# Second attention of a two-block Transformer kernel: row statistics, choice and numbering cut into parts that stand ahead of each tile's addition, and the folded weights split one piece per tile

**Profile.** How to read it: one execution, slowest core, us unless ns; L and a number is a source line. 1 busy time by engine, 2 the same in 40 slices (tenths; PEclk the granted TensorE clock), 3 DMA queues, 4 the chain that set the end, 5 groups by cost and what they waited for, 6 DMA issues and landing times.

```text
span 979.2 us, 16612 instructions
## 1 busy us (share of the span) xinstructions
PE 810.5 (83%) x4534; PEld 695.2 (71%) x4534; DVE 531.9 (54%) x1474; ACT 460.9 (47%) x1301; POOL 424.1 (43%) x398
## 2 busy tenths in 40 slices
PE   3989948999977779869868597668998999999992
PEld 2646617877865768859767597556886888888881
DVE  5758555525563666666666765556332333355352
ACT  1458544555655747746655475334232333333330
POOL 2203546537743658847334166801665222222221
PEclk9899988999996979979988898759999999999997
DMA  8899956877979218109102311151333222246524
GB/s 259 285 302 345 304 197 206 256 220 151 244 174 314 29 61 193 25 11 268 31 1 65 130 50 67 60 166 46 117 119 108 66 66 66 66 153 201 187 87 150
DMA packets 122020, 143.10 MB, mean 146 GB/s; under 512 B 10295, under 2 KB 113516, under 8 KB 120908
## 3 DMA queue, kind: packets, MB, share of 16 engines
q1 hardware_dynamic: 92056, 93.61, 31.6%
q0 software_dynamic: 19856, 38.95, 14.6%
q10 hardware_dynamic: 10022, 9.48, 3.0%
HBM read 71.28 MB, written 70.71 MB: 145 GB/s over the span
## 4 chain that ended last, share of the span: by engine, by line
PE 56%; DVE 12%; issue 10%; POOL 10%; DMA 4%; ACT 4%; DVEq 2%; SPq 1%; ACTq 0%; POOLq 0%
PE psum L654 25%; PE psum L1001 13%; PE psum L941 9%; POOL xs_dram L580 6%; PE psum L923 3%; DVE sm L1865 2%; PE psum L1011 2%; POOL pr L574 2%; PE psum L833 2%; DMA fx<-xs_dram 1%; DMA X<-in_x_dram 1%; PE psum L988 1%; DVE prl L1875 1%; PE psum L933 1%; DVE xstats L1446 1%
## 5 line engine op out<-in xcount | busy, mean ns | idle before, releaser
L600 POOL DMA_INDIRECT yk_dram<-ys,L x71 | 68.2, 960 | 210.4 <-ACT ys L1348 207.4
L1271 ACT ACTIVATE pr<-psum,nmx 128x64 f32<-128x64 f32 x512 | 108.5, 363 | 63.9 <-DVE nmx L1860 63.9
L1936 DVE TENSOR_TENSOR hs<-psum,hs 128x384 f32<-128x384 f32 x71 | 39.7, 559 | 170.3 <-PE psum L1001 142.6
L574 POOL TENSOR_TENSOR pr<-pr,sm 128x1024 f32<-128x1024 f32 x32 | 63.5, 1984 | 123.5 <-DVE sm L1867 123.4
L532 POOL DMA_INDIRECT X<-yl_dram,slots_y x64 | 100.5, 1570 | 36.1 <-issue 15.2
L1001 PE MATMUL psum<-whi,xTh 128*128 x284 | 104.5, 368 | 12.0 <-DVE xTl L1954 12.0
L654 PE MATMUL psum<-w_sb,cz 128*128 x426 | 104.3, 381 | 5.9 <-ACT ys L1348 5.9
L507 POOL DMA_INDIRECT xs_dram<-N,slots x64 | 65.3, 1020 | 96.8 <-DVEq L1619 57.4
L1001 PE MATMUL psum<-whi,xTl 128*128 x284 | 97.4, 343 | 0.0
L1001 PE MATMUL psum<-wlo,xTh 128*128 x284 | 97.2, 342 | 0.0
L941 PE MATMUL psum<-Vh,prh 128*128 128x256 f32 x256 | 48.5, 344 | 57.5 <-DVE prl L1875 57.5
(11 more groups left out here) (312 smaller groups left out, 1883.2 us busy)
## 6 DMA issues: line engine op xcount, KB each, us to landing
fx<-xs_dram SPq DMA_DIRECT2D x80, 130.0 KB, 3.7
xs_dram<-fill SPq DMA_DIRECT2D x4, 2600.0 KB, 19.6
yl_dram<-fy SPq DMA_DIRECT2D x80, 128.0 KB, 3.1
xs<-xs_dram SPq DMA_DIRECT2D x71, 130.0 KB, 2.1
wlo<-in_L_ffn_W_dram SPq DMA_DIRECT2D x4, 1536.0 KB, 9.8
ym<-yk_dram ACTq DMA_DIRECT2D x12, 512.0 KB, 5.2
xs_dram<-cz SPq DMA_DIRECT2D x1, 5200.0 KB, 27.4
xs_dram<-cz SPq DMA_DIRECT2D x8, 650.0 KB, 7.1
```

The costliest lines, as they stand in the source:

```text
L574: po.tensor_tensor(v, v, sm[n % 2][:, :].rearrange("p (a b) -> p a b", b=1).to_broadcast([P, NHEAD, S]), ALU.mult).then_inc(s["a_pn"], 1)
L600: po.indirect_dma_start(YK, bass.IndirectOffsetOnAxis(ap=yid[:, j:j + 1], axis=0), ys[j % YB], None).then_inc(s[f"y_out{j % YB}"], 16)
L1271: last = act(pr[b][:, S * h:S * h + S], bank[2 * b + h // 8][:, S * (h % 8):S * (h % 8) + S], ACT.Exp, bias=nmx[:, h:h + 1])
L1936: tt(hs[j % 2], bank[4 + j % 2][:, 0:H1], hs[j % 2], ALU.mult).then_inc(s["e_hg"], 1)
```

**Old kernel.**

| what | value |
|---|---|
| median of 3 runs | 980.29 us (979.16 to 980.43) |
| profiled execution, its own time | 981.07 us |
| its span in the profile | 979.2 us |
| PE, DVE, ACT, POOL busy | 83%, 54%, 47%, 43% of the span |
| additions of the attention, first and last start | 320.0 and 631.7 us |
| first up-projection matmuls of the experts (L1001) | 648.20 us |
| granted TensorE clock, 600 to 650 us | 0.70 of full speed |
| granted TensorE clock, 700 to 900 us | 1.00 |

**Reference program.**

```python
def _layernorm(x, axis=-1, eps=1e-05):
    m = jnp.mean(x, axis=axis, keepdims=True)
    v = jnp.var(x, axis=axis, keepdims=True)
    return (x - m) / jnp.sqrt(v + eps)
...
    def _L1_xattn_ref(query, key, value, Wq, bq, Wk, bk, Wv, bv, Wo, bo):
        ...
        logits = jnp.einsum('bshd,bShd->bhsS', q, k) / np.sqrt(KEY_SIZE).astype(np.float32)
        weights = jax.nn.softmax(logits, axis=-1)
        attn = jnp.einsum('bhsS,bShd->bshd', weights, v).reshape(b, s, NUM_HEADS * VALUE_SIZE)
        return attn @ Wo + bo

    def _L1_ffn_ref(x, Wr, W1, W2, W3):
        xf = x.reshape(-1, C)
        gate_logits = xf @ Wr
        w, idx = jax.lax.top_k(gate_logits, TOP_K)
        w = jax.nn.softmax(w, axis=-1)
        ...
    # x: (4, 1024, 256), ctx_1024: (4, 64, 256)
    x = x + _L0_xattn_ref(ctx_1024, _layernorm(x, axis=-1), ...)
    x = x + _L0_ffn_ref(_layernorm(x, axis=-1), ...)
    x = x + _L1_xattn_ref(_layernorm(x, axis=-1), ctx_1024, ctx_1024, ...)
    x = x + _L1_ffn_ref(_layernorm(x, axis=-1), L1_ffn_Wr, L1_ffn_W1, L1_ffn_W2, L1_ffn_W3)
```

**Modification.**

`ln_finish`, which made mean and reciprocal root in one run of dependent steps, is cut for the attention's loop into three parts (`ln_open`, two Newton steps, one Newton step with `ln_close`). A function `between(n)` holds one such part, one half of a batch's row statistics, or one part of the choice and the numbering for an iteration; it is called ahead of the wait for the values and the addition. The rows' turn and routing follow a table (`TURNS`) in place of a fixed lag of six tiles, and iterations 17, 22, 23, 32 and 33 turn two. A and V of the next batch are split one piece per tile over eight tiles (A first) in place of two pieces per tile over four; the first values of a batch wait for the last pieces, and the raw A is loaded once its four pieces are used. The first group's scatters start at GpSimd's tile 28 in place of 26, and four, four and eight of the second 16 stand behind the loop, between the norms of the last rows. The memory map of the experts' weights changes (not shown), and the three loads of the second weights are placed around the first loads of rows.

```diff
@@ -64,7 +64,11 @@
 EARLY = FULL // 4 * 4
 SM = SA
 ROWS = NB * T
-LAG = 6
+TURNS = {9 + k: (k,) for k in range(4)} | {14 + k: (4 + k,) for k in range(3)} | {
+    17: (7, 8), 18: (9,), 19: (10,), 20: (11,), 22: (12, 13), 23: (14, 15), 32: (16, 17), 33: (18, 19)}
+LEFT = 20
+RANKED = 26
+CHAINS = (1, 2, 3, 4, 5, 5, 6, 6)
 NHEAD, DH = 16, 64
 PAIRS = NHEAD // 2
 HK = NHEAD * S
...
@@ -392,8 +396,10 @@
                 if b == 1:
                     sp.wait_ge(s["av_ld"], 8)
                 else:
+                    sp.wait_ge(s["av_l"], 8 * (b - 2) + 4)
+                sp.dma_start(araw[:, :, :], AD[b].rearrange("p c (m n) -> p (c m) n", n=512)).then_inc(s["a_in"], 16)
+                if b > 1:
                     sp.wait_ge(s["av_l"], 8 * (b - 1))
-                sp.dma_start(araw[:, :, :], AD[b].rearrange("p c (m n) -> p (c m) n", n=512)).then_inc(s["a_in"], 16)
                 sp.dma_start(vraw, VD[b].rearrange("p (m c) n -> p m (c n)", c=2)).then_inc(s["v_in"], 16)
                 if b == 1:
                     sp.wait_ge(s["consts"], 4)
...
@@ -591,7 +598,7 @@
             def rows_in(m):
 
                 if m % QT == 0:
-                    po.wait_ge(s["n_q"], m // QT + 1)
+                    po.wait_ge(s["n_q"], CHAINS[m // QT])
                 po.tensor_scalar(N[:, m, 0:D], X[:, m, :], rstd[:, m:m + 1], nshift[:, m:m + 1], ALU.mult, ALU.add).then_inc(s["n_r"], 1)
 
             def spread(j):
@@ -606,33 +613,34 @@
             for n in range(TILES):
                 b, r = n // BT, n % BT
                 scale(n)
-                if n + 1 >= LAG:
-                    rows_in(n + 1 - LAG)
-                if b < NB - 1 and 2 <= r < 6:
-                    for v in range(2):
-                        po.wait_ge(s["av_h"], 8 * (b + 1) + 2 * (r - 2) + v + 1)
-                        split_low(1 - b % 2, r - 2, v)
-                for _ in range(1 if 2 <= r < 6 else 3):
+                for m in TURNS.get(n + 1, ()):
+                    rows_in(m)
+                if n >= 2 and (n - 2) // BT < NB - 1:
+                    b, r = (n - 2) // BT, (n - 2) % BT
+                    po.wait_ge(s["av_h"], 8 * (b + 1) + r + 1)
+                    split_low(1 - b % 2, r % 4, r // 4)
+                for _ in range(3 if n < 2 else 2 if n < 8 or n % 2 or n == 16 else 1):
                     if late:
                         b_, k_, t_ = late.pop(0)
                         collect(b_, k_, t_, t_ + 1)
-                if n == TILES - 6:
+                if n == 28:
                     po.wait_ge(s["rout"], LG + 1)
                     po.wait_ge(s["xs_fill"], 16 * YB)
                     scatter(0, 0, 5)
-                if n == TILES - 5:
+                if n == 29:
                     scatter(0, 5, 10)
-                if n == TILES - 4:
+                if n == 30:
                     scatter(0, 10, GM)
-                if n == TILES - 3:
-                    second(0)
-                    scatter(1, 0, 5)
-                if n == TILES - 2:
-                    scatter(1, 5, 10)
-            rows_in(TILES + 1 - LAG)
-            scatter(1, 10, GM)
-            for m in range(TILES + 2 - LAG, TILES):
+            second(0)
+            scatter(1, 0, 4)
+            for m in TURNS[TILES + 1]:
                 rows_in(m)
+            for m in range(LEFT, LEFT + QT):
+                rows_in(m)
+            scatter(1, 4, 8)
+            for m in range(LEFT + QT, TILES):
+                rows_in(m)
+            scatter(1, 8, GM)
 
             for j in range(SA):
                 spread(j)
...
@@ -912,7 +920,7 @@
                     if n == 0:
                         pe.wait_ge(s["av_ld"], 8)
                     elif n % BT == 0:
-                        pe.wait_ge(s["av_l"], n)
+                        pe.wait_ge(s["av_l"], n - 4)
                     pe.wait_ge(s["a_xl"], n + 1)
                     if n >= 2:
                         pe.wait_ge(s["a_ex"], n - 1)
@@ -936,6 +944,8 @@
                 def values(n):
                     k = n // BT % 2
                     pe.wait_ge(s["a_pl"], n + 1)
+                    if n and n % BT == 0:
+                        pe.wait_ge(s["av_l"], n)
                     for i, (a, w) in enumerate(((prh, Vh), (prl, Vh), (prh, Vl))):
                         for c in range(PAIRS):
                             last = nc.tensor.matmul(bank[7][:, 0:D], a[:, c * P:c * P + P], w[k][:, c, :],
@@ -944,39 +954,40 @@
 
                 xpose(0)
                 for n in range(TILES + 2):
-                    m = n - LAG
+                    turned = TURNS.get(n - 1, ())
                     if n >= 2:
                         ppose(n - 2)
                     if n < TILES:
                         logits(n)
-                    if m >= 1:
-                        pe.wait_ge(s["xt_a"], m)
-                    if m == GM + 2:
+                    if turned:
+                        pe.wait_ge(s["xt_a"], turned[-1] + 1)
+                    if n == RANKED:
                         pe.wait_ge(s["r_m"], LG + 1)
                         rank(bank[6][:, D:D + P], bank[6][:, D + P:D + 2 * P]).then_inc(s["r_pt"], 1)
                     if n + 1 < TILES:
                         xpose(n + 1)
                     if n >= 3:
                         pe.wait_ge(s["a_xu"], n - 2)
-                    if m >= 1:
-                        route(m - 1)
+                    for m in turned:
+                        route(m)
                     if n >= 2:
                         values(n - 2)
-                    if m >= 0:
+                    for k, m in enumerate(TURNS.get(n, ())):
                         pe.wait_ge(s["n_r"], m + 1)
-                        if n + 1 < TILES:
+                        if k == 0 and n + 1 < TILES:
                             pe.wait_ge(s["a_xl"], n + 2)
-                        turn_rows(m)
+                        turn_rows(m, 6, D * k)
 
                 pe.wait_ge(s["a_xu"], TILES)
                 pe.wait_ge(s["a_ex"], TILES)
-                z = TILES + 2 - LAG
-                route(z - 1)
-                for m in range(z, TILES):
+                for m in range(LEFT, TILES):
                     pe.wait_ge(s["n_r"], m + 1)
                     turn_rows(m, m % QT)
-                    if m > z:
-                        route(m - 1)
+                    if m == LEFT:
+                        route(m - 2)
+                    if m == LEFT + QT + 1:
+                        pe.wait_ge(s["ro_sb"], 1)
+                    route(m - 1)
                 route(TILES - 1)
 
             def experts():
...
@@ -1278,11 +1289,11 @@
                     for h in range(2):
                         act(prh[:, 512 * h:512 * h + 512], bank[4 + h], ACT.Copy).then_inc(s["a_ph"], 1)
 
-                def split_high(n, v):
-
-                    b, m = n // BT, n % BT - 2
-                    if b == NB - 1 or not 0 <= m < 4:
+                def split_high(n):
+
+                    if n < 2 or (n - 2) // BT >= NB - 1:
                         return
+                    b, v, m = (n - 2) // BT, (n - 2) % BT // 4, (n - 2) % 4
                     ac.wait_ge(s["v_in" if v else "a_in"], 16 * (b + 2))
                     raw, high = ((araw, Ah), (vraw, Vh))[v]
                     act(pieces(high, 1 - b % 2)[:, m, :], raw[:, m, :], ACT.Copy).then_inc(s["av_h"], 1)
@@ -1294,18 +1305,17 @@
                 xn(1)
                 xhigh(0)
                 for n in range(TILES + 2):
-                    m = n - LAG
-                    if m >= 1:
-                        turned(m - 1)
+                    both_ = TURNS.get(n - 1, ())
+                    for k, m in enumerate(both_):
+                        turned(m, 6, D * k, both_[-1])
                     if n >= 2:
                         phigh(n - 2)
-                    split_high(n, 0)
                     if n + 1 < TILES:
                         xhigh(n + 1)
-                    split_high(n, 1)
                     if n + 2 < TILES:
                         xn(n + 2)
-                    if m == GM + 2:
+                    split_high(n)
+                    if n == RANKED:
                         weight_exp(0)
                     if n < TILES:
                         expo(n)
@@ -1314,15 +1324,14 @@
                     if n == TILES:
                         high(1)
 
-                z = TILES + 2 - LAG
-                turned(z - 1)
+                for k, m in enumerate(TURNS[TILES + 1]):
+                    turned(m, 6, D * k, TURNS[TILES + 1][-1])
                 table(3, ACT.Silu)
-                ac.wait_ge(s["sc1"], 16 * GM)
-                ac.wait_ge(s["sc2"], 16 * GM)
+                for m in range(LEFT, LEFT + QT):
+                    turned(m, m % QT)
+                high(2)
                 high(3)
-                ac.wait_ge(s["a_o"], TILES)
-                high(2)
-                for m in range(z, TILES):
+                for m in range(LEFT + QT, TILES):
```

(210 more changed lines are left out.)

**Effect.** New time over old: 0.9605, so faster.

The changed kernel takes 941.01 us (median of 4 runs, 939.47 to 944.46) against 980.36 us, a ratio of 0.9605 with a 95% interval of 0.9578 to 0.9633. The profiled execution took 939.47 us.

The account below looks back on a forecast made before the run. The prediction took TensorE to set the attention's undisturbed tile at 7.4 us, with VectorE idle 1.99 us of it. Its terms, -45 + 19 - 7, gave -33 to -36 us, hence 945 us, range 928 to 962.

Parts of the forecast that it names:

- choice and numbering: VectorE's choice and numbering in the attention: forecast still longer than the idle time in four iterations, 12 us.
- a step is 7.4 us: Attention: an undisturbed tile takes 7.4 us, set by TensorE.
- the idle 1.99 us: VectorE's wait for the values in each undisturbed attention tile; parts of about 1.3 to 1.7 us should vanish into it.
- How much earlier GpSimd reaches tile 28: Attention: GpSimd should reach tile 28 some 45 us earlier than at 587.01.
- The wait of a batch's first values for GpSimd's last piece of V: Attention: first values of three batches wait for V, split behind a 1.91 us scaling; about 3 us each.
- 19 us more from tile 28 to the last scatter: GpSimd's scatter tail from tile 28: about 62 us, 15 longer, with the queue's stalls perhaps 19.
- the way before as 46.5 us: Kernel before: GpSimd was taken to be through with its 32 scatters 46.5 us after reaching tile 28.
- fourteen rows behind tile 28: GpSimd's tail from tile 28: fourteen rows counted, with four scalings and a landing, in about 62 us.
- The 7 us forecast back after the last scatter: Last scatter to first up-projection: the 15 us there shrink by about 7, as the weights' splitting is already done.
- The sum: Whole kernel: -45 + 19 - 7 = -33 to -36 us, with the experts' loop itself unchanged.
- The sign and the range: Whole kernel: faster by over 0.2% with chance 0.95, within 0.2% 0.02, slower 0.03; range 928 to 962 us.
- the choice and the border: Two terms: choice and numbering, 12 us left in the attention; scatter tail 19 us longer, then 7 us back.

**Why the gain came, and where the forecast was off.**

**The main cause.** VectorE's statistics, choice and numbering had stood between the addition of a tile and the sums that the next tiles hang on, while in an undisturbed step (from one tile's addition to the next) VectorE stood idle for 2 us ahead of the addition, waiting for TensorE's values. Put into that wait, they cost next to nothing. With the parts moved back behind the addition and all else kept, the kernel took 979.34 us, 0.9978 of the time before (0.9947 to 1.0009), against 0.9605 (0.9578 to 0.9633) with them ahead. Order alone is thus worth 3.7%, nearly the whole gain. With the cut into parts undone as well the kernel took 990.76 us, slower than before (1.0077); so the rest of the change, even splitting and turns and late scatters, brings no gain of its own. Whether the parts could gain as much without this rest was not run.

**Idle time and size of the parts.** The forecast held that a step is 7.4 us, set by TensorE, and that parts of 1.3 to 1.7 us vanish in the idle 1.99 us. The steps with parts are 7.0 to 8.1 us, but for the first, 9.2, against 12.85 and 15.0 before, so this was right in the main. Most parts are longer than forecast, though: fourteen of the eighteen last 1.9 to 2.6 us and one 3.0, whatever number of tiles they hold. In most of them VectorE's first instruction lasts 0.6 to 1.4 us instead of 0.16, until GpSimd's splitting beside it is through: one that starts at 467.20 ends at 467.94, GpSimd's piece at 467.91. The page "SBUF — State Buffer" of the Trainium skill, in its section "Who interferes with whom", has the rule: a VectorE instruction with two SBUF inputs contends with a GpSimd instruction that reads SBUF, and whichever is second is blocked until the first is through. These rows agree. With two pieces split in one tile VectorE could be held up for longer than that: a four-column instruction lasted 3.75 us and ended with GpSimd's second piece, though by the trace, whose spans of GpSimd are rough, both pieces had started after it.

**That the cut matters too.** With the runs of mean and root left whole but ahead of the addition the kernel took 957.4 us (0.9761): a run of 5.0 us does not fit into 2 us, and the addition behind it came 3.5 us late. The granted clock differs as well: from 320 to 500 us TensorE was granted 0.91 of 2.4 GHz before and with whole runs behind the addition, 0.98 with parts behind it, and 0.99 in the changed kernel. Before, its values waited six times for 3.4 to 5.7 us in this stretch, and behind one of 3.81 us the granted clock was 0.53 (473 to 475 us), near the lower of its two levels, and eight matmuls took 2.02 us instead of 1.20; with parts behind, no wait of the values was longer than 3.3 us. Yet with the parts behind, TensorE was busy 151.3 of these 180 us, no more than with whole runs (152.5 us, part of them at 1.2 GHz) and far less than the 170.3 us of the changed kernel. A high clock is no gain where the engine waits.

**How much earlier GpSimd reaches tile 28: the step that was mis-sized.** The forecast had 45 us, and the traces have 56.0 (587.01 to 531.00). The term that failed is choice and numbering, put at 12 us over the idle time in four steps. These four are 9.20, 11.39, 7.28 and 7.96 us, 6.2 us over four undisturbed ones, and 4.0 of these are a wait for V; about 2 us are theirs, as they too stand in VectorE's wait now. Another 2.8 us were no gain of VectorE's at all: before, GpSimd came to tile 28 only when it had issued five scatters of tile 27, and these stand behind tile 28 now. The wait of a batch's first values for GpSimd's last piece of V was forecast at three times 3 us: the list of waits has 8.8 us in three, and the steps that hold them are 2.5, 4.5 and 4.0 us too long, 11 in all. Right in kind and nearly in size. But nothing shows it to be a cost of the new splitting on balance: with pieces split in pairs again these waits vanished and the kernel took 948.3 us (0.9630, 0.9569 to 0.9691), as the twelve steps with pairs in them grew by 14.4 us and the three without the wait shrank by 9.4.

**What is given back at the border.** The border is the way from the last addition to the first up-projection of the experts. The forecast had 19 us more from tile 28 to the last scatter, and the traces have 23.9 (47.97 to 71.87). It took the way before as 46.5 us, which leaves out the last scatter, and counted fourteen rows behind tile 28 where there are sixteen; these slips are worth 1.5 and 1.1 us, and nearly cancel in the difference. The part that was missing in the sum is the last eight rows, which took 10.58 us and not the 4.3 that they need: VectorE makes the low parts of the last two weights at that time, two instructions of 3.35 us that became 8.12. With these two all but left out the rows took 4.29 us, the border fell from 37.9 to 31.3 us, and the time was 938.33 us against 943.99 beside it. The intervals of the two times touch, and it is the timelines that settle this. The 7 us forecast back after the last scatter, as the weights are by then split, were 7.6 (13.22 to 5.62): before, ScalarE's splitting of weights stood in the chain of waits there until 641.96, and now the chain goes straight from the landing of the last scatter to the load of the first rows.

**The sum.** The forecast had 33 to 36 us. Of 56.0 less 23.9 plus 7.6 came 39.7 up to the first up-projection, and the experts gave 1.8 more. The sign and the range held, but by some luck: two terms, the choice and the border, were wrong in opposite directions.

**What to carry to other kernels.**

In an engine that works in program order, look for its regular wait and put work that nobody needs at once ahead of it, not behind the instruction that ends it; cut this work to the length of the wait, for what sticks out is paid, and the cut alone gains little (here 1% against 3.7%). Work moved into such a gap meets whatever another engine does there: see whether the two block each other before the parts are sized. And follow the work behind the loop: of 62 us gained in the attention 22.6 went again at its border with the experts, as the scatters had been hidden under the old, slower tiles and two engines now collide there (6 us).

**What the runs showed of the hardware.**

A VectorE instruction of four columns with two inputs in SBUF lasts 0.16 us with GpSimd idle and up to 3.75 us beside GpSimd's subtractions of 128x512, so the blocking is not bound to large instructions. It goes both ways: eight GpSimd rows of 0.54 us took 10.58 us beside two VectorE subtractions of 128x3072.

An issue of an indirect DMA on GpSimd is held up as well. It takes 0.97 us, and 3.72 us when it comes 0.5 us behind such a subtraction, here in the kernel without the low parts of the last two weights:

```profile
559.15 0.97 POOL L587 DMA_INDIRECT xs_dram<-N,slots  x1 [0.30 <-issue]
559.96 3.35 DVE L1918 TENSOR_TENSOR wlo<-wlo,whi 128x3072 fp32r<-128x3072 f32 x1
...
560.43 3.72 POOL L587 DMA_INDIRECT xs_dram<-N,slots  x1 [0.30 <-issue]
```

It is no single case: in the eight traces thirteen such issues overlap one of these subtractions and last 2.6 to 4.1 us, and each ends 0.8 to 0.9 us behind the end of the subtraction. The same section of the Trainium skill's page "SBUF — State Buffer" says that a tensor_tensor was seen not to stall a DMA issued by GpSimd, and infers that this is because it takes only the read interface of the ports that the two engines share; here it does stall them, and the measurement decides.
